# Five position planes formed over four tile slots instead of three, and what follows them moved

**Profiler page.** One profiled execution on the slowest core, in us unless ns is written; L12 is line 12 of the kernel. 1 busy time (PEld: TensorE's weight loads), 2 busy tenths in 40 slices (PEclk: granted clock), 3 DMA queues, 4 the chain that ended last, 5 costly groups with the idle time before them and its releaser, 6 DMA issues.

```text
span 1203.1 us, 26290 instructions
## 1 busy us (share of the span) xinstructions
PE 1145.4 (95%) x7856; PEld 811.4 (67%) x7856; DVE 699.5 (58%) x1425; ACT 418.1 (35%) x806; POOL 226.7 (19%) x279
## 2 busy tenths in 40 slices
PE   5798999999999999999999999999999999899993
PEld 3586776776566666666666666666666667799993
DVE  7898999994443433444155433443344586776666
ACT  1576656663000000000022101111123236677682
POOL 2000000000011121111200000000112236567762
PEclk8998999999999999999999999999999999999997
DMA  6111011013344424443334303332214324223377
GB/s 157 57 44 39 27 30 32 26 34 103 79 99 94 90 56 96 107 94 74 70 103 140 93 29 110 99 104 68 33 62 148 118 83 127 89 81 99 123 203 204
DMA packets 77196, 105.98 MB, mean 88 GB/s; under 512 B 13559, under 2 KB 62510, under 8 KB 76988
## 3 DMA queue, kind: packets, MB, share of 16 engines
q1 hardware_dynamic: 63997, 75.26, 21.0%
q0 software_dynamic: 11376, 25.55, 9.3%
q10 hardware_dynamic: 1740, 4.11, 1.3%
HBM read 77.00 MB, written 37.49 MB: 95 GB/s over the span
## 4 chain that ended last, share of the span: by engine, by line
PE 83%; DVE 9%; DMA 2%; issue 2%; ACT 2%; DVEq 1%; ACTq 0%; POOL 0%; SPq 0%; POOLq 0%
PE ps L2005 45%; PE ps L2059 11%; PE ps L1983 7%; PE ps L1951 5%; PE ps L2173 5%; PE ps L2187 5%; DVE v_b L1244 3%; PE ps L1919 1%; DMA h_ring<-h_dram 1%; PE ps L1930 1%; DVE adj L1151 1%; PE ps L2087 1%; PE ps L2107 1%; ACT v_b L1089 1%; DMA adj<-y_dram 0%
## 5 line engine op out<-in xcount | busy, mean ns | idle before, releaser
L2005 PE MATMUL ps<-v_a,adj 125*125 125x512 f16 x1375 | 297.3, 379 | 0.0
L2005 PE MATMUL ps<-v_b,adj 125*125 125x512 f16 x1250 | 270.2, 379 | 1.4 <-DVE v_b L1269 1.4
L2005 PEld LDWEIGHTS ps<-v_a,adj 125*125 (+1 forms) x1375 | 187.6, 137 | 109.0
L2005 PEld LDWEIGHTS ps<-v_b,adj 125*125 x1250 | 170.6, 136 | 100.8 <-issue 1.8
L964 ACT ACTIVATE t_hi<-ps,cinv 125x256 f32<-125x256 f32 x125 | 59.1, 473 | 453.9 <-PE ps L2005 399.5
L1251 DVE SCALAR_TENSOR_TENSOR t_hi<-ps,cinv,t_hi 125x256 f32<-125x256 f32 x125 | 60.2, 482 | 236.1 <-ACT t_hi L964 236.1
L1244 DVE TENSOR_TENSOR v_b<-v_b 125x2560 f16<-125x2560 f16 x125 | 180.2, 1485 | 4.4 <-PE ps L1951 4.0
L2059 PE MATMUL ps<-v_b,adj 125*125 125x512 f16 x625 | 139.8, 380 | 0.0
L939 ACT ACTIVATE adj<-ps 125x625 f32 (+1 forms) x125 | 112.2, 906 | 66.9 <-PE ps L1951 66.1
L1983 PE MATMUL ps<-v_a,adj 125*125 125x512 f16 x500 | 124.0, 380 | 0.0
L2059 PEld LDWEIGHTS ps<-v_b,adj 125*125 125x125 f16 x625 | 83.4, 137 | 45.8 <-issue 0.4
(11 more groups left out here) (282 smaller groups left out, 985.9 us busy)
## 6 DMA issues: line engine op xcount, KB each, us to landing
h_ring<-h_dram SPq DMA_DIRECT2D x125, 125.0 KB
v_a<-L_ffn_W SPq DMA_DIRECT2D x32, 256.0 KB, 3.3
v_b<-L_ffn_W SPq DMA_DIRECT2D x32, 256.0 KB, 3.2
adj<-w_dram SPq DMA_DIRECT2D x16, 512.0 KB, 5.3
adj<-y_dram SPq DMA_DIRECT2D x8, 560.0 KB
w_dram<-w_hi SPq DMA_DIRECT2D x32, 128.0 KB, 1.9
hx_dram<-h_dram POOLq DMA_DIRECT2D x25, 125.0 KB, 2.4
hx_dram<-x POOLq DMA_DIRECT2D x25, 125.0 KB, 3.3
```

Source lines behind the costliest of these rows:

```text
L2005: last = te.matmul(ps[0:NP, u, :], of_tile(adj[0:NP, 0:ADJ], i, u, a * NP, NP), source[:, a, :], start=(a == 0), stop=(a == T - 1))
```

**Old kernel.**

- median of 3 runs: 1208.03 us (1205.19 to 1209.38)
- profiled execution, its own time: 1204.89 us
- its span, first to last instruction: 1203.1 us
- TensorE busy: 1145.4 us, 95% of the span
- VectorE busy: 699.5 us, 58%
- ScalarE busy: 418.1 us, 35%
- POOL busy: 226.7 us, 19%
- chain of waits, by engine: PE 83%, DVE 9%, DMA 2%, issue 2%, ACT 2%
- mean granted clock of TensorE: 0.986 of full

**Task.**

```python
def reference(x, src, dst, ...):             # x: 3125 nodes x 256 features, 103125 edges
    h = silu(layernorm(x) @ W_in.T + b_in)
    # six steps: term = (segment_sum(term[src], dst) / degree) / i ; out += term
    x = x + linear_diffusion(h, src, dst) @ W_out.T + b_out
    # mixture of experts on layernorm(x): 8 experts, the best 2 of each row
    xn = layernorm(layernorm(x)) * gamma + beta
    logits = xn @ Wr + br
    w, idx = softmax(top_k(logits, 2))
    for e in range(8):
        y_e = gelu(xn @ W1[e] + b1[e]) @ W2[e] + b2[e]    # 256 -> 512 -> 256
    return x + sum_e w_full[e] * y_e
```

**Change tried.** The planes of tables b are formed one, two, one, one in slots 10 to 13 of VectorE (they were two, two, one in slots 10 to 12), and with that on ScalarE in slots 11 to 14 (they were in 11 to 13). On TensorE their products stand behind slots 13 to 16 (they stood behind 12 to 15), two planes behind slot 13, one behind each of the others. On VectorE the expert table moves from slot 17 to slot 16, and the row tables from slot 15 to slot 17.

```diff
-        PLANES_AT = {0: (0, 1), 1: (2, 3), 2: (4,)}
-        POSITIONS_AT = {12: (0, 1), 13: (1, 2), 14: (2, 4), 15: (4, GB)}
+        PLANES_AT = {0: (0,), 1: (1, 2), 2: (3,), 3: (4,)}
+        POSITIONS_AT = {13: (0, 2), 14: (2, 3), 15: (3, 4), 16: (4, GB)}
...
                 for n in PLANES_AT.get(j - 10, ()):
                     one_plane(planes_b, n, FA, FB, tile_b, chunk16, pin_b if n >= GA else None, oh_pos_b[n])
+                if j == 16:
+                    experts_of(FB, ends_b, FA)
                 if j == 17:
-                    experts_of(FB, ends_b, FA)
-                if j == 15:
                     dve.wait_ge(S["tok_ps"], 2)
                     rows_of(ps[:, 7, 0:PB], FA, FB)
```

**After the run.** New time over old: 1.0064, so slower.

The changed kernel is slower: 1214.98 us, the median of 10 runs (1213.02 to 1221.34), against 1207.56 us before in as many (1205.19 to 1212.02). The ratio is 1.0064, with a 95% interval of 1.0045 to 1.0083. That is 7.4 us where 5.1 were forecast. The profiled execution took 1212.70 us, its span is 1210.9 us.

What follows compares the result with a forecast made beforehand. TensorE, busy 95% of the span, was taken as the bound, so the end moves where it waits. Late gather 3.8 us plus half clock 1.3 gave +5.1: 1210.0 us profiled, 1213.1 median; own range 1211 to 1215.

Steps and rivals of the forecast that it cites:

- both terms of the sum: Tile 21 beginning 3.8 us later through late gather 22, plus 1.3 us lost to the half clock in tile 20.
- The plane wait comes back one tile later: TensorE behind tile 13 waits 1.5 us for ScalarE's plane 1, until 1055.1; tile 14 begins 0.2 us earlier.
- the term of 3.8 us: Tile 21 on TensorE begins at 1082.65 instead of 1078.81, because gather 22's rows land late: 3.8 us.
- the scatters' median of 2.8: Issue-to-landing time of POOL's scatters of the same row count and size, taken for gather 22: 2.8 us.
- The 4.1 us bound: Upper bound on gather 22's landing, from its issue at 1071.21 to its transposes at 1075.33 before: 4.1 us.
- The clock behind it: TensorE's clock falls late in the gather wait; 3.5 us at half level in tile 20 lose 1.3 us.
- The 38%: Share of half-clock time lost, from ten equal matmuls taking 0.76 us at full level and 1.23 at half.
- The wait of 4.49 us: TensorE's wait up to 25.72, called the longest before, with half clock from 21.50 to 31.65; evidence for a clock fall.
- Clock holds: Rival: no clock fall at tile 20's wait, only the late gather counts; +3.8, 1211.8 us; chance 0.25.
- mostly covered: Rival: VectorE reaches the row tables 3 us sooner, rows land at 1077.1; about +1, 1209 us; chance 0.12.
- Faster: Rival: plane wait and tile 21's wait go, row tables end by 1072.2; -2.7, 1205.3 us; chance 0.08.
- The long half clock: Rival: long half clock in tile 20 and a late gather landing; +7.3, 1215.3 us; chance 0.10.

Runs made afterwards that it cites:

- e1: Changed kernel with row tables in VectorE's slot 16 and expert table in slot 17; 1209.82 us, ratio 1.0003 to the kernel before.
- e2: Changed kernel's tables kept, planes and products put back in the slots of the kernel before; 1215.51 us, ratio 1.0056 to the kernel before.
- e7: The changed kernel itself, no edit, run beside e8; 1214.47 us, ratio 1.0050 to the kernel before.
- e10: The changed kernel itself, no edit, run beside e9; 1216.41 us, ratio 1.0073 to the kernel before.
- e9: Changed kernel plus unused matmuls on TensorE, 26 ahead of plane 1's products and 72 ahead of the gather 22 wait; 1213.71 us, ratio 1.0041 to before.
- e5: Kernel before with products one tile later and expert table cut in two, in slots 16 and 18; 1205.77 us, ratio 0.9979 to before.
- e6: On top of e1, only plane 0 multiplied behind slot 13, planes 1 and 2 behind slot 14; 1207.54 us, ratio 0.9995 to the kernel before.
- e3: Changed kernel plus 72 unused matmuls on TensorE ahead of its wait for gather 22; 1213.48 us, ratio 1.0049 to the kernel before.
- e8: e3 run again, beside the changed kernel (e7); 1214.05 us, ratio 1.0047 to the kernel before.
- e4: Changed kernel with e6's products, expert table cut into slots 14 and 15, row tables in slot 16; 1207.38 us, ratio 0.9992 to before.

**Why the prediction was right.**

The direction, the mechanism and the place were as forecast, and e1 and e2 showed that the tables' move is the cause; the time lies inside the range of 1211 to 1215 us, by 0.02 us, and that is luck: both terms of the sum were too small, and a third was missing. The size was 5.1 us in the prediction, 7.4 in the times, and 8.4 in the trace (tile 21 begins at 1086.53 + 0.68 = 1087.21, instead of 1078.81). Step by step, with the offset of 0.68 us:

| step | predicted | measured |
|---|---|---|
| TensorE begins tile 14 | 1055.8 | 1056.18 |
| low half of tile 16 starts | 1068.5 | 1070.21 |
| expert table starts | 1069.2 | 1071.14 |
| row tables start | 1075.3 | 1077.27 |
| gather 22 issued | 1077.3 | 1079.86 |
| transposes of tile 22 | 1080.1 | 1083.06 |
| rest of tile 20 behind them | 2.55 + 1.3 | 4.15 |

*The plane wait comes back one tile later.* Right: 1.75 us at 1054.69, where 1.5 near 1055.1 was forecast. With the offset the wait ends at 1055.37. The gain of 0.2 us at tile 14 wasn't there, 0.1 us was lost: ScalarE began the gelu 0.24 us behind plane 0 [0.24 <-issue], where the prediction put it at once. From the gelu to plane 1 it was 2.75 us, as forecast. The end of no gain, which the prediction named for a cold start of the products, was nearer, but not for that reason.

*What the sum didn't have.* The clock fell behind the plane wait, and tile 14 took 4.26 us (1055.50 to 1059.76) instead of 2.88: 1.4 us. Together with tile 14's start it makes up the 1.7 us by which tile 16's low half was late. The prediction didn't consider a fall at so short a wait; the kernel before had none behind its 1.63 us (1.00 from 1052 to 1054). Two of the three profiles of the changed kernel (e7 and e10) don't have one either.

*The tables.* The durations carried over: from the start of the expert table to that of the row tables 6.13 us against 6.1, and the wait inside tile 20, ahead of its first results, was 0.69 against 0.6. Ahead of the expert table 0.2 us were added: 0.93 us from the low half to the table instead of 0.71.

*The gather.* Here is the step that was most short: the term of 3.8 us, which the runs put at 5.3 without a fall of the clock (e9). Besides the 0.4 us at tile 14 and the 0.2 ahead of the expert table, two sizes were short. From the row tables' start to POOL's start it was 2.59 us and not 1.98: the chain has 0.72 us of "issue" between VectorE's drain and POOL's instruction, where I took 0.30 from a POOL that was already running. And from issue to transposes it was 3.20 us, not the scatters' median of 2.8. The 4.1 us bound held. In the other runs it was 3.0 to 4.0 us. The Trainium skill's "DMA: Bandwidth & Descriptors", section "Anatomy of one DMA — SWDGE (gpsimd) path", would give an estimated 2.3 us here; the measurement decides against it.

*The clock behind it.* Right, and a little more than forecast: 1.6 us instead of 1.3. The half level lasted about as long under work as assumed (from 1082.38 until about 1085.7, some 3.3 us against 3.5), but each us lost more: a run of six matmuls and three takes 1.28 us from start to start at the half level (1082.78 to 1084.06) and 0.66 at the full (1087.08 to 1087.74), 48% lost and not 38. The 38% came from the lengths of two runs of matmuls, not from the distance from start to start, which is what they cost; by their lengths the six matmuls would give 41% (0.85 and 0.50 us). The Trainium skill's "TensorE: Matmul & The Clock Gate", section "Wait — 56ns, not 53.3ns?", gives 106.7 ns for a matmul of 128 columns at the half level and 55.6 at the full, 48% as well, and this trace agrees with it. The pair of matmuls from the earlier trace rows was the worse guide. The wait of 4.49 us from the same rows was a poor one too: it began at 21.23 and the clock was at half from 21.50, so it doesn't show a fall late in a wait; nor was it the longest, since TensorE stood for 7.1 us ahead of its first matmul.

*The rivals.* "Clock holds" and "mostly covered" are out by the trace: the fall is there in each of this kernel's three profiles, and the gather wait is 5.1 or 5.2 us in each. "Faster" failed at the point which the prediction named: the row tables end at 1078.3, with the offset 1078.9, 6.7 us later than it needs. The long half clock gave 1215.3 us and is nearest to the time measured, but by another sum: not one long fall, but two short ones and a later gather.

**What to carry to other kernels.**

When a step is moved, look for the first transfer that hangs on it and for the place where its data is used, and count back: here the row tables had 7 us between their end and the transposes that need them (1068.26 to 1075.33 before), and moving them two tiles later used all of it up. Of two steps on one engine, the one with a transfer behind it goes first; the other, which here has nobody waiting for it until tile 22, can be cut and put into later gaps; together with the products one tile later, that made the kernel faster than either version (e5). Spreading work over more slots helped only where the engine at the end of the chain asked a slot later for each piece (e6); two pieces asked for in one slot waited 1.75 us for what their producer did between them (e1).

**What the runs showed of the hardware that was not expected.**

- The clock fell to its half level at a wait of only 1.75 us, in this profile and in those of e1, e3 and e8, but not in e7 and e10, whose program is the same there. It cost 1.4 us of tile 14 in this profile. The same happened ahead of the planes, where all the programs are equal: seven of the twelve profiles (e1, e2, e4, e5, e6, e8, e9) have one or two falls between 1025 and 1043 us, the other five none. Three of these ten falls come within a microsecond of the end of a wait of 1.7 to 2.0 us; the other seven come without any wait, up to 1.2 us behind 2.4 us of matmuls of 8 columns each (in e6 those run from 1033.96 to 1036.36, and the clock is 0.58 from 1037 to 1038). From the matmul behind the second of two such waits, at 1030.38 before, to plane 0 on ScalarE it is 20.8 us without a fall in between, 22.4 to 22.5 with one and 24.1 with two. Falls like these are part of the spread of the times. Why it falls in one execution and not in another stays open.
- POOL's first gather after a wait of 10 us started 0.9 us behind the drain that released it (1078.3 to 1079.18), and lay 1.24 us on POOL where the next lay 0.96 (some gathers and scatters that hadn't waited lay as long); the next one came 0.30 us behind it.
- From POOL's start of gather 22 to the transposes that wait for it: 3.20 us here, 3.24 in e2, 3.32 in e3, 3.02 in e4, 3.10 in e7, but 4.02 in e1 and 3.99 in e5. The scatters' median of 2.8 us is not a stand-in for a gather of the same bytes.
